# Graph attention layer 2: two of six row variances from dot products on TensorE, and the affine step ahead of the segment maxima

## The diff under test

The statistics instructions for l and z go. The source rows s are already on chip transposed (`srcT`); TensorE multiplies them with three prepared columns (`vec_cols`), and VectorE and GpSimd make the two variances from these dot products, the earlier inverse roots and constants. In VectorE's pass the affine step of the previous block moves ahead of the maxima, and the addition of b3 goes to the place behind them; in ScalarE's pass the exponential and the copy of the logits move behind the norm of u. `elu_lnb` and `b3_b` are centred once in the set-up.

```diff
+                c.do(nc.vector.tensor_copy(m["elu_lnb"][:, :], centred[:, 1, :]))
+                c.do(nc.vector.tensor_copy(m["b3_b"][:, :], centred[:, 2, :]))
...
+                def row_variances(r):                      # GpSimd, right behind norm(r)
+                    t = rs[r % 2]
+                    if 0 <= r + 3 < G:
+                        if r + 3 >= 4:
+                            pool.wait_ge(dots_read, r)
+                        c.then(nc.gpsimd.tensor_tensor(wv[:, 0, :], t[:, 0, 0:U], t[:, 0, 0:U], ALU.mult))
+                        nc.gpsimd.tensor_scalar(shares[(r + 3) % 4][:, :], wv[:, 0, :], -4.0 * F * LN_EPS, fixed[:, 0:1],
+                                                ALU.mult, ALU.add).then_inc(shared, 1)
+                    if 0 <= r + 1 < G:
+                        pool.wait_ge(dots_read, r + 2)
+                        rl = t[:, 0, col["l"]:col["l"] + U]
+                        c.do(nc.gpsimd.tensor_tensor(wv[:, 1, :], rl, rl, ALU.mult))
+                        c.then(nc.gpsimd.tensor_scalar(wv[:, 2, :], dots[(r + 1) % 4][:, :, 2], 4.0 * F, fixed[:, 2:3],
+                                                       ALU.mult, ALU.add))
+                        c.do(nc.gpsimd.tensor_scalar(wv[:, 3, :], wv[:, 1, :], -F * LN_EPS, fixed[:, 1:2], ALU.mult, ALU.add))
+                        c.then(nc.gpsimd.tensor_tensor(wv[:, 2, :], wv[:, 2, :], rl, ALU.mult))
+                        nc.gpsimd.tensor_tensor(st[(r + 1) % 2][:, col["z"]:col["z"] + U, 2], wv[:, 2, :], wv[:, 3, :], ALU.add
+                                                ).then_inc(z_var, 1)
...
                 for r in range(-3, G + 2):                 # GpSimd's pass
                     norm(r)
+                    row_variances(r)
                     if r + 5 < G:
                         gathers(r + 5)
...
+                def dot_rows(r):                           # TensorE, between pe_sums and pe_feat
+                    pe.wait_ge(core.copied, 4 * r + 2)
...
+                    for u in range(U):
+                        for k in range(KC):
+                            t = nc.tensor.matmul(core.ps_probs[:, 2 * DOTS + 3 * u:3 * DOTS + 3 * u],
+                                                 core.srcT[r % 2][:, k, u * P:(u + 1) * P], m["vec_cols"][:, k, :],
+                                                 start=(k == 0), stop=(k == KC - 1))
+                    t.then_inc(dotted, 1)
...
                         core.act_tail(act, r)              # ScalarE's pass
-                    if 0 <= r + 2 < G:
-                        core.act_logits(act, r + 2)
-                    if 0 <= r + 1 < G:
-                        core.act_exp(act, r + 1)
                     (exponential of y, norm of u)
+                    if 0 <= r + 1 < G:
+                        core.act_exp(act, r + 1)
+                    if 0 <= r + 2 < G:
+                        core.act_logits(act, r + 2)
                     (norm of z)
...
-                    for u in range(U):                     # VectorE, in lift
-                        t = nc.vector.bn_stats(st[now % 2][:, col["l"] + u, :], lifted[r % NL][:, u, :])
+                def lifted_variance(r, k):
+                    v.wait_ge(dotted, k + 1)
+                    v.wait_ge(shared, k + 1)
+                    c.do(nc.vector.scalar_tensor_tensor(out=st[r % 2][:, col["l"]:col["l"] + U, 2], in0=ps_dots[:, :, 1], scalar=4.0 * F,
+                                                        in1=shares[k % 4][:, :], op0=ALU.mult, op1=ALU.add))
+                    nc.vector.tensor_copy(dots[k % 4][:, :, :], ps_dots).then_inc(dots_read, 1)
...
-                    for u in range(U):                     # VectorE, in z_stats, now add_b3
-                        t = nc.vector.bn_stats(st[r % 2][:, col["z"] + u, :], z[k % NZ][:, u, :])
...
                     if 0 <= r + 2 < G:                     # VectorE's pass
-                        lift(r + 2, r)
+                        lift(r + 2)
                     if 0 <= r < G:
-                        z_stats(r, r)
                         core.v_weighted(v, r, 2, y[r % NY])
                         core.v_weighted(v, r, 3, y[r % NY])
                         (statistics of o)
+                    if 0 <= r - 1 < G:
+                        affine_rows(r - 1)
                     if 0 <= r + 1 < G:
                         core.v_maxima(v, r + 1)
-                    if 0 <= r - 1 < G:
-                        affine_rows(r - 1)
+                    if 0 <= r + 2 < G:
+                        lifted_variance(r, r + 2)
+                    if 0 <= r < G:
+                        add_b3(r)
                     if 0 <= r - 1 < G:
                         finish_rows(r, r - 1)
```

More of the change, by code:

```diff
@@ L1280, in gat2_phase @@
         root = sb("root", [P, 2, 6 * U])
+        dots = [sb(f"dots{i}", [P, U, 3]) for i in range(4)]
+        shares = [sb(f"shares{i}", [P, U]) for i in range(4)]
+        wv, fixed = sb("wv", [P, 4, U]), sb("fixed", [P, 3])
         queue = m["gather_sems"].all[12:28]
@@ L1289, in gat2_phase @@
                              "pool_n"))
+        dotted, dots_read, shared, z_var, fixed_ready = (
+            sem(n) for n in ("dotted", "dots_read", "shared", "z_var", "fixed_ready"))
+        ps_dots = core.ps_probs[:, 2 * DOTS:2 * DOTS + 3 * U].rearrange("p (u q) -> p u q", u=U)
         col = dict(s=0, d=U, o=2 * U, u=3 * U, l=4 * U, z=5 * U)
@@ L1325, in norm @@
                         pool.wait_ge(rows_d_ready, r + 2)
+                    if 0 <= r - 1 < G:
+                        pool.wait_ge(z_var, r)
                     s, w, t = st[(r - 1) % 2], wk, rs[r % 2]
@@ L1354, in _ @@
                     gathers(r)
+                pool.wait_ge(fixed_ready, 3)
                 for r in range(-3, G + 2):
                     norm(r)
+                    row_variances(r)
                     if r + 5 < G:
@@ L1396, in sides @@
                                          rows_d_ready if s else rows_s_ready, r + 1)
+                def dot_rows(r):
+                    pe.wait_ge(core.copied, 4 * r + 2)
+                    if r >= 2:
+                        pe.wait_ge(core.p_read, r - 1)
+                    if r >= 1:
+                        pe.wait_ge(dots_read, r)
+                    for u in range(U):
[4 more added lines that the diff above has]
+                    t.then_inc(dotted, 1)
                 for r in range(-2, G):
@@ L1402, in _ @@
                         core.pe_sums(pe, r)
+                    if 0 <= r + 2 < G:
+                        dot_rows(r + 2)
                     if 0 <= r + 1 < G:
@@ L1408, in _ @@
                     if 0 <= r + 1 < G:
+                        if r + 2 < G:
+                            pe.wait_ge(dots_read, r + 3)
                         core.pe_probs(pe, r + 1)
@@ L1462, in _ @@
                 c.wait()
+                for k, (n, more) in enumerate(((3, 4.0), (5, 1.0), (4, 0.0))):
+                    nc.vector.tensor_scalar(fixed[:, k:k + 1], m["cov"][:, n:n + 1], more, float(F), ALU.add, ALU.mult
+                                            ).then_inc(fixed_ready, 1)
                 def rows_stats(r, k):
@@ L1472, in rows_stats, with lift @@
                     c.do(t)
-                def lift(r, now):
+                def lift(r):
                     v.wait_ge(rows_s_ready, r + 1)
@@ L1481, in lift, with add_b3 @@
                                                    ).then_inc(lifted_done, 1)
-                    v.wait_ge(lifted_done, r + 1)
-                    for u in range(U):
-                        t = nc.vector.bn_stats(st[now % 2][:, col["l"] + u, :], lifted[r % NL][:, u, :])
-                    c.do(t)
-                def z_stats(r, k):
+                def lifted_variance(r, k):
[4 more added lines that the diff above has]
+                    nc.vector.tensor_copy(dots[k % 4][:, :, :], ps_dots).then_inc(dots_read, 1)
+                def add_b3(k):
                     v.wait_ge(lifted_ready, k + 1)
@@ L1492, in z_stats @@
                                             ).then_inc(z_added, 1)
-                    v.wait_ge(z_added, k + 1)
-                    for u in range(U):
-                        t = nc.vector.bn_stats(st[r % 2][:, col["z"] + u, :], z[k % NZ][:, u, :])
-                    c.do(t)
                 def affine_rows(k):
```

## The computation

```python
xp = (x @ lin_w).reshape(N, 8, 32)
alpha = leaky(a_i[dst] + a_j[src]);  alpha = softmax of alpha over the edges of each dst
out = segment_sum(xp[src] * alpha[:, :, None], dst).reshape(N, 256)
out = (out - mean) * rsqrt(var + 1e-5) * ln_w + ln_b
out = elu(out) + x
...
x = _layernorm(x + that)          # a row without edges becomes norm(2*x + elu(ln_b))
x = _layernorm(x + layer_3(x))    # a row without edges becomes norm(x + b3)
```

## The kernel as it stood

| | before |
|---|---|
| median time | 4619.88 us |
| time of the profiled execution | 4622.39 us |
| its span in the profile | 4620.6 us |
| VectorE busy, whole span | 3491.3 us (76%) |
| GpSimd busy, whole span | 3234.3 us (70%) |
| ScalarE busy, whole span | 2142.7 us (46%) |
| VectorE busy from 3000 to 3600 us | 553.12 us (92%) |
| ScalarE busy from 3000 to 3600 us | 462.39 us (77%) |
| GpSimd busy from 3000 to 3600 us | 450.97 us (75%) |
| TensorE busy from 3000 to 3600 us | 437.92 us (73%) |

### Profiler output for the unedited kernel

How to read it: one execution, slowest core, us unless ns; L and a number is a source line. 1 busy time by engine, 2 the same in 40 slices (tenths; PEclk the granted TensorE clock), 3 DMA queues, 4 the chain that set the end, 5 groups by cost and what they waited for, 6 DMA issues and landing times. The chain is left out here.

```text
span 4620.6 us, 54098 instructions
## 1 busy us (share of the span) xinstructions
PE 3555.2 (77%) x15602; PEld 2482.4 (54%) x15602; DVE 3491.3 (76%) x9201; ACT 2142.7 (46%) x4280; POOL 3234.3 (70%) x3604
## 2 busy tenths in 40 slices
PE   4888999996888888857777737777777777558875
PEld 3656777774565555535454425454554545346553
DVE  6999999995888888862212128999999999769885
ACT  1222333333666666642222226777777777622222
POOL 2444677756888888838888866777777777367776
PEclk9899999998989999979988867777777777779998
DMA  4555676553444444435555533333333333145553
GB/s 136 217 207 208 220 238 237 227 212 129 151 149 155 152 152 151 150 108 105 103 102 102 100 72 91 107 105 104 109 100 113 99 109 107 64 145 180 166 160 120
DMA packets 335987, 653.76 MB, mean 141 GB/s; under 512 B 61242, under 2 KB 241255, under 8 KB 323148
## 3 DMA queue, kind: packets, MB, share of 16 engines
q1 hardware_dynamic: 211084, 429.70, 27.4%
q0 software_dynamic: 122304, 220.50, 19.2%
q10 hardware_dynamic: 2304, 0.11, 0.0%
HBM read 351.95 MB, written 309.21 MB: 143 GB/s over the span
## 5 line engine op out<-in xcount | busy, mean ns | idle before, releaser
L879 PE MATMUL ps_sum<-msg,same 128*128 128x264 f32 x1960 | 575.2, 449 | 101.4 <-DVE y_g L899 55.1
L879 PEld LDWEIGHTS ps_sum<-msg,same 128*128 128x128 f32 x1960 | 419.6, 224 | 245.4 <-DVE y_g L899 102.3
L1228 DVE COPY adds_add<-ps_add_add 128x1024 f32<-128x1024 f32 x49 | 60.0, 1225 | 507.2 <-PE ps_add_add L1255 492.1
L433 PEld LDWEIGHTS ps_dots_d<-vec_cols,turns_d 128*128 128x128 f32 x3136 | 377.2, 192 | 114.1 <-issue 59.8
L456 PE MATMUL ps_rank_d<-pick,coefT_d 128*128 128x512 f32 x784 | 422.7, 625 | 1.8 <-DVE x_d L472 1.1
L424 ACT ACTIVATE turns_d<-ps_turn_d 128x512 f32<-128x512 f32 x392 | 231.0, 595 | 405.1 <-PE ps_turn_d L414 398.9
L1245 PE MATMUL ps_sum_add<-equal_add,mrow_add 128*128 128x256 f32 (+3 forms) x784 | 282.6, 524 | 161.0 <-ACT mrow_add L1179 161.0
L570 POOL DMA_INDIRECT node_slot<-slot_s,one_idx x196 | 193.5, 987 | 286.3 <-DMA node_slot<-slot_s,one_idx 145.1
L433 PE MATMUL ps_dots_d<-vec_cols,turns_d 128*128 128x64 f32 x3136 | 379.1, 274 | 8.6 <-ACT turns_d L424 8.1
L808 PE MATMUL ps_probs<-ident,probs 8*128 8x8 f32 x784 | 141.8, 304 | 289.5 <-ACT probs L801 289.5
L1144 POOL DMA_INDIRECT mid_rows<-adds_add,aidx_add x196 | 310.0, 1582 | 72.0 <-issue 58.9
(11 more groups left out here) (257 smaller groups left out, 9642.5 us busy)
## 6 DMA issues: line engine op xcount, KB each, us to landing
x_d<-x_dram SPq DMA_DIRECT2D x49, 2048.0 KB
out_dram<-x_d SPq DMA_DIRECT2D x49, 2048.0 KB
ends<-dst_rows_dram SPq DMA_DIRECT2D x98, 256.0 KB, 4.7
run_rows<-kept_g SPq DMA_DIRECT2D x49, 512.0 KB, 3.1
mid_rows<-kept_g SPq DMA_DIRECT2D x49, 512.0 KB, 4.5
mid_rows<-own_g SPq DMA_DIRECT2D x49, 512.0 KB, 5.9
end_rows<-lifted_g SPq DMA_DIRECT2D x49, 512.0 KB, 3.5
end_rows<-y_g SPq DMA_DIRECT2D x49, 512.0 KB
```

Source lines behind the costliest of these rows:

```text
L433: t = self.nc.tensor.matmul(self.ps_dots[k % 2][:, 3 * j:3 * j + DOTS], self.turns[q % 2][:, c, u * P:(u + 1) * P], self.m["vec_cols"][:, ...
L879: t = self.nc.tensor.matmul(self.ps_sum[j % 2][:, 0:H * HW], self.same[r % 2][:, tri(u, j):tri(u, j + 1)], self.msg[:, u, :, :].rearrange( ...
```

## Forecast, written ahead of the run

It took GpSimd's program and the ring through ScalarE, not VectorE alone, as bounds; operations added, Newton-step savings taken off, it expected 25.3 us a block, 0.8 us x 50 = 40 us less: 4580 us, range 4505 to 4630 us.

## Measured

The edit hardly moved the run time (-0.3%).

The changed kernel takes 4607.62 us (median of 20 runs, 4588.62 to 4621.14) against 4620.76 us (median of 20, 4608.12 to 4630.78): ratio 0.997, 95% interval 0.9959 to 0.9981, so 13 us less. Its profiled execution took 4588.62 us and was the fastest of the 20, so its times may lie a little under the usual ones; a second profile stands among the experiments.

A forecast was written before the change was run, and what follows sets the result against it.

The forecast's parts named there:

- VectorE alone would need 22.6 us a block: VectorE's pass: 2.8 us of statistics and most of a 1.1 us wait go, 0.4 us of reads come in.
- the ring: ScalarE's root, GpSimd's Newton step, ScalarE's norms, exponentials, copies, next root: still 25.8 us a block without VectorE.
- GpSimd's own work of 23.9 us: GpSimd's block without its 2.2 us root wait; seven small operations add 2.3 us, reaching 26.2 us.
- The Newton step: On GpSimd: its first and last instructions, slowed beside VectorE's lift and b3 addition, give back some 1.0 to 1.7 us.
- the block comes out at 25.3 us: Expected time of one block in the changed stage, against 26.1 us before.
- 25.8 + 0.6 us: The ring's 25.8 us plus 0.6 us that ScalarE may lose, exponential and transposes lying closer together.
- 0.8 us x 50 blocks = 40 us: Whole changed stage: 0.8 us less in each of about 50 blocks, 40 us less in all.
- The other side: GpSimd stays slowed by VectorE, seven operations add to the ring: 26.8 us a block, 4655 us; chance of slower 0.16.

## Review

### Why the prediction had the mechanism right and the size wrong

The main cause of the small gain: the change frees VectorE, which was 92% busy, but lengthens GpSimd's program, and GpSimd, which executes its instructions in order, had only 2.2 us a block to spare, its wait for the inverse root of the norms from ScalarE. Its program grew from 23.88 to 25.07 us a block and the wait shrank to 0.43 us, so the block is 25.5 to 25.6 us instead of 26.1 us, although VectorE lost 2.8 us of statistics and nearly all of a 1.1 us wait. With the seven new GpSimd operations put on VectorE the kernel took 4577.0 us instead of 4604.8 us. With 1.0 us a block less on ScalarE it took 4605.8 us, no change. And with three long VectorE instructions cut to a quarter on top of that, GpSimd's own instructions untouched, it took 4552.3 us.

Point by point:

- *VectorE alone would need 22.6 us a block, and the kernel would not get that.* Right in the conclusion: the block stayed above 25 us, and VectorE's busy share fell to 85%. The 22.6 us were too low, since they counted only the one wait that the trace of before showed; after the change VectorE also waits 1.3 us a block for TensorE's sums and 1.2 us for gathered rows. With the seven operations on VectorE the block was 25.1 us, GpSimd waiting 1.9 us of it for the end of VectorE's pass.
- *A ring, a closed chain of steps from GpSimd through ScalarE and back, is almost as long, 25.8 us.* It does not bound the changed kernel. A Relu shortened by 1.0 us a block changed nothing, neither by itself nor with the seven operations moved (4579.3 against 4577.0 us). Why it became shorter than the 25.8 us of before, with the Newton step or because waits inside it went, is not shown.
- *GpSimd's own work of 23.9 us grows by 2.3 us for seven operations.* Right: the stretch from the Newton step to the first gather grew from 0.16 to 2.40 us.
- *The Newton step, GpSimd's refinement of the inverse root, gives 1.0 to 1.7 us back.* Right for that step: 3.57 to 2.42 us, since the addition of b3 no longer meets its last instruction (1.25 to 0.23 us); the lift still meets its first (1.00 to 0.82 us in the mean).
- *So the block comes out at 25.3 us.* Here the sum failed. How 25.3 us is added up is not written out: the ring gives 25.8 + 0.6 us less 1.0 to 1.7, which is 24.7 to 25.4 us, and GpSimd's program 23.9 + 2.3 us less 1.0 to 1.7, which is 24.5 to 25.2 us. GpSimd's program is the path that counted, and its sum put two terms at nothing. The first is the wait for the root, of which 0.4 us stays, about the time of ScalarE's two activations. The second is every GpSimd instruction outside the Newton step, taken to be as long as before. But VectorE's long instructions were only moved, and met others. Of the eight gathers, the multiplication by ln_w now met the first (1.12 to 1.87 us in the mean), the scan of the maxima, which the affine step had pushed back, the third (1.00 to 1.46 us), and the addition of b3 the fifth (1.00 to 1.86 us), while the fourth and the seventh came free (1.35 to 1.02 and 1.74 to 1.21 us). Together the gathers grew from 11.35 to 12.71 us. The first scatter, which one of the last instructions of VectorE's pass had met before, came free as well, and the scatters shrank by 0.98 us; the variances shrank by 0.28 us. So GpSimd's program went from 23.88 to 25.07 us: plus 2.24 us for the operations, minus 1.15, 0.98 and 0.28 us, plus 1.36 us. The three terms that the sum left out add up to only 0.10 us; that they nearly cancel is luck. With the wait for the root the block is 25.50 us in one profile and 25.63 us in another, 0.5 to 0.6 us less than before where 0.8 us were forecast.
- *0.8 us x 50 blocks = 40 us.* The stage is not 50 equal blocks: its first eight passes became 5 us longer (173.2 to 178.3 us from the first variances on). The whole stage took 21 to 27 us less in two profiles. The medians show 13 us (4620.8 to 4607.6 us) and, in a second set, 21 us (4625.8 to 4604.8 us). The difference between those is of the size by which the earlier stages differ between two executions of the same kernel: the stage began at 2701 us in one and at 2717 us in the other. Behind the last scatter of the stage seven profiles of kernels with the change have 558.5 to 561.0 us left, the only one of before 557.4 us. Whether the change costs something outside its stage was not settled.
- *The other side: GpSimd's instructions stay slowed and the seven operations come on top, 26.8 us a block and 4655 us.* Where 26.8 us comes from is not written out; 25.8 + 2.3 us would be 28.1 us. Something like it happened where the dot products were used without the new order of VectorE's and ScalarE's steps: 4640.6 us, ratio 1.0024 to the kernel before, a block of 26.27 us with a Newton step of 3.47 us. So the gain of the change comes from the new order together with the dot products; the dot products alone cost 0.24%. The new order without them was not tried.

How VectorE holds GpSimd up can be read in the timeline of the changed kernel:

```profile
3214.03 1.26 DVE L1555 TENSOR_TENSOR y_g<-y_g,lnw_b 128x1024 f32<-128x1024 f32 x1
3214.04 1.00 POOL L1312 DMA_INDIRECT row_s_g<-mid_rows,slots  x1 [0.31 <-issue]
...
3237.80 1.22 DVE L1555 TENSOR_TENSOR y_g<-y_g,lnw_b 128x1024 f32<-128x1024 f32 x1 [0.16 <-ACT y_g L1469]
3238.07 1.96 POOL L1312 DMA_INDIRECT row_s_g<-mid_rows,slots  x1 [0.53 <-issue]
3239.05 1.22 DVE L1556 TENSOR_TENSOR y_g<-y_g,lnb_b 128x1024 f32<-128x1024 f32 x1
...
3240.33 1.01 POOL L1312 DMA_INDIRECT row_s_g<-mid_rows,slots  x1 [0.31 <-issue]
...
3450.18 1.20 DVE L1549 TENSOR_TENSOR z_g<-lifted_g,b_b 128x1024 f32<-128x1024 f32 x1
3450.32 3.07 POOL L1320 DMA_INDIRECT row_d_g<-mid_rows,end_idx  x1 [0.30 <-issue]
3451.31 1.21 DVE L1561 SCALAR_TENSOR_TENSOR y_g<-y_g,row_d_g 128x1024 f32<-128x1024 f32 x1
...
3452.55 1.23 DVE L1563 SCALAR_TENSOR_TENSOR y_g<-ey_g,y_g 128x1024 f32<-128x1024 f32 x1
```

A gather's instruction that nothing meets takes 1.00 us. The one at 3238.07 us, which starts 0.27 us into the multiplication by ln_w, ends 1.00 us after that multiplication does. The one that starts at 3450.32 us, in the addition of b3, takes 3.07 us: it ends 0.9 us after the second of the three VectorE instructions, the first two of which follow each other without a gap; this happens in 5 of 39 blocks, while in 33 VectorE pauses 0.16 us or more behind the addition and the gather takes 1.94 us. What counts is where the gather starts. Of 468 instructions of gathers and scatters from 2900 to 3900 us, 149 start 0.1 us or more into a VectorE instruction of 1024 elements with two inputs, and 144 of these end 0.87 to 1.02 us behind it. Where both start within 0.03 us of each other, as at 3214.04 us, either can come first: in the two profiles of the changed kernel together the gather took 1.00 us and VectorE's instruction 1.26 to 1.28 us nine times, the gather 2.07 us and VectorE's instruction 1.21 us twice.

The Trainium skill, "SBUF — State Buffer", section "SBUF: two separate sides", says that VectorE and GpSimd share one pair of ports as an exclusive lock: whichever starts first has it for the whole instruction, VectorE with two inputs in SBUF only against a GpSimd instruction that reads SBUF. The gathers, which read their index columns in SBUF, agree with that at 1.96 and 3.07 us. In the other direction there is little to see: 116 long VectorE instructions that start while a transfer's instruction runs take 1.22 us in the mean, and only at nearly equal starts do they take 0.05 us more.

### What to carry to other kernels

Before work is moved from a busy engine to one that looks less busy, add up the whole in-order program of the receiving engine over one block, with its gaps for issuing: an engine at 75% busy had only 2.2 us of 26.1 us to give, and seven operations of 0.2 to 0.3 us each took 2.24 us. When long VectorE instructions are moved away from one GpSimd instruction, look up in the timeline which GpSimd instructions they will meet instead, and count both; here 1.15 and 0.98 us gained at two places came with 1.36 us lost at a third. Of a wait, count as free only what can go: here 0.4 us of the 2.2 us stayed. A second engine's ring that seems almost as long in the trace of before need not bound the kernel after the change, so test it by shortening it, not by its sum.

### What the runs showed of the hardware that was not expected

- Instructions that only start an indirect transfer are stretched by VectorE as well: from 1.00 us to 1.96 us by one `tensor_tensor` of 1024 elements a partition, and to 3.07 us by two such long instructions without a gap between them. Cutting three long instructions to 256 elements brought the mean of the gathers from 1356 and 1354 ns to 1186 and 1099 ns. The Trainium skill, "SBUF — State Buffer", section "Who interferes with whom", infers that `tensor_tensor`, which takes only the read side of the shared pair, does not stall the making of descriptors. These indirect transfers' instructions are stalled all the same; whether it is by the reading of their index column or by the making of descriptors, no run here separates.
- The stall depends on the start alone, not on how much of the two overlaps: a gather or scatter that starts first takes 0.99 to 1.00 us beside a long VectorE instruction that starts later (38 times in the kernel before), one that starts 0.1 us or more into it ends 0.9 to 1.0 us behind it, and at nearly equal starts, within 0.03 us, it was 1.00 us nine times and 2.07 us twice.
